# Two stage heads moved into the ends of the stages before them: the first cross-attention's and the experts'

**Trace summary.** How to read it: one execution, slowest core, us unless ns; L and a number is a source line. 1 busy time by engine, 2 the same in 40 slices (tenths; PEclk the granted TensorE clock), 3 DMA queues, 4 the chain that set the end, 5 groups by cost and what they waited for, 6 DMA issues and landing times. The chain is left out here.

```text
span 2273.1 us, 50874 instructions
## 1 busy us (share of the span) xinstructions
PE 1814.5 (80%) x16174; PEld 1326.1 (58%) x16174; DVE 1719.4 (76%) x4051; ACT 1493.4 (66%) x2635; POOL 1211.0 (53%) x1170
## 2 busy tenths in 40 slices
PE   3777777599999954545478589999959999999998
PEld 2565555366666641222255467777746777777776
DVE  5899997488889859999778468888856665666653
ACT  1788888477777755555468567777725666666665
POOL 2566666388888866878767358888840000000000
PEclk9999999699999985555589789999989999999999
DMA  5000000111111020000000000000000000000000
GB/s 145 2 1 0 0 0 2 32 24 34 22 22 33 15 95 18 0 0 0 1 1 0 12 10 6 9 6 6 1 1 1 10 9 9 0 9 9 9 9 10
DMA packets 63113, 32.44 MB, mean 14 GB/s; under 512 B 27736, under 2 KB 59568, under 8 KB 63024
## 3 DMA queue, kind: packets, MB, share of 16 engines
q1 hardware_dynamic: 60576, 30.42, 5.1%
q10 hardware_dynamic: 2448, 0.90, 0.2%
HBM read 27.12 MB, written 4.19 MB: 14 GB/s over the span
## 5 line engine op out<-in xcount | busy, mean ns | idle before, releaser
L3203 DVE SCALAR_TENSOR_TENSOR m_z<-psum,bias_col,m_hb 128x304 f32<-128x304 f32 x256 | 134.6, 532 | 145.4 <-ACT m_hb L3048 134.2
L215 POOL TENSOR_SCALAR mln_ve<-mln_mv 128x4 f32<-128x4 f32 x16 | 3.8, 237 | 432.7 <-DVE mln_mv L193 432.7
L3048 ACT ACTIVATE m_hb<-psum,bias_col 128x304 f32<-128x304 f32 x256 | 131.1, 512 | 139.6 <-PE psum L2944 137.6
L2947 PE MATMUL psum<-m_xt,w_gate 128*128 128x304 f32 x512 | 174.4, 422 | 7.6 <-DVE m_z L3203 7.2
L1438 POOL TENSOR_TENSOR x_gated<-x_score,x_gate 128x1232 f32<-128x1232 f32 x64 | 168.8, 2638 | 13.1 <-ACT x_score L1373 11.3
L2944 PE MATMUL psum<-m_xt,w_fc 128*128 128x304 f32 x512 | 174.3, 422 | 0.6 <-ACT m_xt L3040 0.6
L2956 PE MATMUL psum<-m_hid,w_proj 128*128 128x304 f32 x512 | 170.2, 419 | 0.0
L500 POOL TENSOR_SCALAR_AFFINE_SELECT a_prob<-a_prob 128x1024 f32<-128x1024 f32 x128 | 137.6, 1097 | 52.0 <-ACT a_prob L545 51.3
L1380 ACT COPY x_pT<-psum 77x512 f32<-77x512 f32 x256 | 135.8, 581 | 42.9 <-PE psum L1251 41.3
L1445 POOL TENSOR_TENSOR x_gated<-x_gated,x_rden 128x1232 f32<-128x1232 f32 x64 | 143.8, 2247 | 32.8 <-DVE x_rden L1524 27.5
L539 ACT ACTIVATE a_prob<-psum 128x1024 f32<-128x1024 f32 x128 | 129.5, 1030 | 45.5 <-PE psum L649 27.0
(11 more groups left out here) (407 smaller groups left out, 5565.9 us busy)
## 6 DMA issues: line engine op xcount, KB each, us to landing
x_ctx<-in_ctx_dram SPq DMA_DIRECT2D x32, 154.0 KB
x_mask<-in_mask_BxSxS_ik_dram SPq DMA_DIRECT2D x64, 77.0 KB, 2.6
x_resident<-in_x_dram SPq DMA_DIRECT2D x8, 512.0 KB, 7.3
out_dram<-x_resident SPq DMA_DIRECT2D x8, 512.0 KB, 3.2
x_gate<-in_fside_BxSxS_dram SPq DMA_DIRECT2D x16, 154.0 KB, 2.5
w_fc<-in_L_ffn_w_c_fc_dram SPq DMA_DIRECT2D x1, 2048.0 KB, 10.0
w_gate<-in_L_ffn_w_gate_dram SPq DMA_DIRECT2D x1, 2048.0 KB, 15.0
const<-in_const_dram SPq DMA_DIRECT2D x1, 607.0 KB, 7.5
```

The source lines that it names most:

```text
L2947: pe.matmul(psum[:, 4 + k % 2, 0:N * K], core.w_gate[:, e, f * P:(f + 1) * P], rhs, start=True, stop=True).then_inc(sem["g_ps"], PER_STEP)
L3048: act.activation(hb[:, k % 2, :], psum[:, 2 + k % 2, 0:N * K], ACT.Identity, bias=bias[:, fcb + k:fcb + k + 1]).then_inc(sem["h"], PER_STEP)
L3203: dve.scalar_tensor_tensor(out=z[:, k % 2, :], in0=psum[:, 4 + k % 2, 0:N * K], scalar=bias[:, gb + k:gb + k + 1], in1=hb[:, k % 2, :], op ...
```

**Starting point.**

| what | before |
|---|---|
| device time, median of 3 runs | 2278.32 us (2278.26 to 2285.49) |
| profiled execution: own time, span | 2274.95 us, 2273.1 us |
| mean granted TensorE clock | 0.892 of full |
| busy: TensorE, VectorE, ScalarE, GpSimd | 80%, 76%, 66%, 53% of the span |
| end of a0's last residual | 415.26 us |
| end of x1's last residual | 1688.87 us |

**Computes.**

```python
x = x + _L0_attn_ref(_layernorm(x), ...)         # 16 heads of 8, tanh softcap, causal, softmax
x = x + _L0_xattn_ref(_layernorm(x), ctx, ctx, fside, mask, ...)   # boundary 1 lies ahead of this line
x = x + _L0_ffn_ref(_layernorm(x), ...)
x = x + _L1_attn_ref(_layernorm(x), ...)
x = x + _L1_xattn_ref(_layernorm(x), ctx, ...)
x = x + _L1_ffn_ref(_layernorm(x), ...)          # boundary 2 lies ahead of this line

# _L0_xattn_ref: queries from x, keys and values from the 77 rows of context
logits = einsum('bhqd,bhkd->bhqk', q, k) / sqrt(dh) + (1 - mask) * -1e9
attn = softmax(logits) * group_prob
out = einsum('bhqk,bhkd->bhqd', attn, v) @ wo_k + wo_b

# _L1_ffn_ref: 8 experts, each row goes to its best 2, with a fixed capacity per expert
logits = einsum('btc,ce->bte', x, router_w) + router_b
top_k_logits, expert_indices = top_k(logits, 2)
pos = cumsum(one_hot, axis=0) * one_hot - 1      # place of a row in its expert's buffer
buf = zeros((E, capacity, C)).at[expert, pos].add(x)
o = silu((buf @ w_c_fc + b_c_fc) * (buf @ w_gate + b_gate)) @ w_c_proj + b_c_proj
```

**Modification.** The first boundary: the steps of x0's head for its first quad (and the statistics and half of the normalising of its second) are called from a0's last segments, through a dictionary `after` that each stage hands to the one before it. The first two quads' loads of context, mask and gate are issued during a0, so x0's small buffers lie behind a0's and no longer on top of them. `segments(..., led=True)` leaves out the opening segment; its steps stand in `run` now. The two PSUM banks PV and MISC change places.

The second boundary: the experts' statistics, normalising, router, choice of experts, places and dispatch of the first iteration are called from x1's last segments, and the counts and dispatched rows use PSUM banks 0 and 1 there. What m writes early lies on top of x1 buffers that are done by then.

The other stages are only rewritten so that each returns its steps. The diff below ignores changes of indentation.

```diff
-def segments(engine, n_quads, segment):
+def segments(engine, n_quads, segment, led=False):
...
+    if not led:
         segment(None, fixed(0), None, fixed(1))
     segment(fixed(0), fixed(1), None, fixed(2))
...
@@ l0_attention, vector @@
             if l:
                 statistics(l)
+            elif h:
+                stage.wait_x(dve, 2)
+                dve.wait_ge(core.opened, 2)
+                after["statistics"](0)
+            elif c:
+                after["statistics"](1)
...
             if p:
                 divide(p, 2)
                 divide(p, 3)
+            if c and not h:
+                after["masks"](0)
+            elif not c and not h:
+                after["values"]()
...
@@ l0_attention, gpsimd @@
             if l:
                 ln.rsqrt(pool, l)
+            elif h:
+                pool.wait_ge(core.opened, 2)
+                after["roots"](0)
+            elif c:
+                after["roots"](1)
             if p:
                 for m in range(4, NM):
                     mask(p, m)
+            if p and h and not l:
+                after["blank"]()
...
@@ l0_attention, scalar @@
             if p:
                 exp(p, 7)
+            if p and not c:
+                after["input"]()
+                after["normalise"](1, (0, 1))
...
             if l:
                 input_copy(l, c)
+            elif h:
+                act.wait_ge(core.opened, 2)
+                after["normalise"](0, (0, 1))
+            elif c:
+                after["context"]()
...
             if l:
                 queries_copy(l, 0)
+            elif h:
+                after["normalise"](0, (2, 3))
+            elif c:
+                after["keys"]((0, 1))
             if c:
                 exp(c, 6)
+            if c and not h:
+                after["keys"]((2, 3))
...
@@ l0_attention, tensor @@
             if p:
                 values(p, 6, True)
                 values(p, 7, True)
+            if p and not c:
+                after["values"]()
...
             if l:
...
                 turn_input(l)
+            elif c and not h:
+                pe.wait_ge(core.opened, 2)
+                after["context"]()
             if p:
                 turn_values(p, 3)
+            if p and not c:
+                after["queries"]()
...
             if l:
                 queries(l, 0)
+            elif c and not h:
+                after["keys"]()
             if p:
                 project(p)
...
                 keys(h, 2)
+            elif c:
+                after["input"]()
...
@@ l0_cross, tensor @@
-        first = Quad(1, 0)
+            before.last(pe, "tanh")
+            scores(first, 0, None)
+            turn_context(second, first)
+            scores(first, 1, None)
+            keys(second)
+            scores(first, 2, None)
+            turn_input(second)
+            stage.enter(pe)
+            segments(pe, N_QUADS, segment, led=True)
+
+        def lead_context():
+            before.last(pe, "kqT")
             turn_context(first, None)
-        keys(first)
-        turn_input(first)
-        segments(pe, N_QUADS, segment)
+
+        return dict(run=run, context=lead_context, keys=lambda: keys(first), input=lambda: turn_input(first),
+                    values=lambda: values_in(first), queries=lambda: queries(first, None))
...
@@ l0_cross, scalar @@
+            queries_copy(first, None)
+            context_copy(second, first)
+            normalise(second, (2, 3))
+            exp(first, 0)
+            stage.enter(act)
+            segments(act, N_QUADS, segment, led=True)
...
@@ l0_cross, gpsimd @@
+            stage.enter(pool)
             pool.memset(v[1][:], 0.0).then_inc(sem["blank"], 1)
-        segments(pool, N_QUADS, segment)
+            segments(pool, N_QUADS, segment, led=True)
...
@@ l0_cross, vector @@
+            masks(second, None)
+            before.last(dve, "x_out")
+            maximum(first, 0)
+            subtract(first, 0, None)
+            stage.enter(dve)
             dve.wait_ge(sem["blank"], 2)
-        segments(dve, N_QUADS, segment)
+            segments(dve, N_QUADS, segment, led=True)
...
@@ l1_cross, tensor @@
                 turn_second(p)
+                if c and not h:
+                    pe.wait_ge(core.opened, 6)
+                    after["input"](0)
+                elif p and not c:
+                    after["dispatch"](0)
+                    after["dispatch"](1)
...
                 turn_first(h)
+            elif c:
+                after["input"](1)
+            else:
+                after["dispatch"](2)
+                after["dispatch"](3)
...
                 queries(h)
+            elif c:
+                after["router"]()
...
+                    if not h:
+                        after["logits_read"]()
                 project(c)
+                if not h:
+                    after["places"]()
...
                 feed(p, 0)
+                if not c:
+                    after["dispatch"](4)
...
                 feed(p, 1)
+                if not c:
+                    after["dispatch"](5)
+                    after["dispatch"](6)
+                    after["dispatch"](7)
...
@@ l1_cross, scalar @@
                 context_copy(l)
+            elif c and not h:
+                act.wait_ge(core.opened, 6)
+                after["input"](0)
+            elif not c:
+                after["slots"](0)
+                after["slots"](1)
...
                 first_copy(h)
+            elif c:
+                after["input"](1)
...
@@ l1_cross, gpsimd @@
                 roots(l, 1)
+            elif h:
+                pool.wait_ge(core.opened, 6)
+                after["roots"](0)
+                after["roots"](1)
...
@@ l1_cross, vector @@
                 maximum(h, 0)
                 subtract(h, 0, c)
+            if c and not h:
+                after["choose"]()
             if c:
                 second_sum(c)
                 second_statistics(c)
+            if c and not h:
+                after["keys"]()
+                after["slots"](0)
+                after["slots"](1)
+            elif not c and not h:
+                after["slots"](4)
...
                 first_statistics(l)
+            elif h:
+                dve.wait_ge(core.opened, 6)
+                after["statistics"](0)
+                after["statistics"](1)
...
                 values_copy(l, c)
+            elif h:
+                after["normalise"](0)
+                after["normalise"](1)
+            elif c:
+                after["slots"](2)
+            else:
+                after["slots"](5)
+                after["slots"](6)
             if p:
                 normalise_third(p, 0)
                 normalise_third(p, 1)
+                if c and not h:
+                    after["slots"](3)
+                elif not c:
+                    after["slots"](7)
                 residual(p)
...
@@ moe, scalar @@
+            for n in range(2, N):
+                slots_copy(1, n, 0)
+            stage.enter(act)
...
@@ moe, vector @@
-        for s in range(STREAMS):
-            statistics(1, s)
-        for s in range(STREAMS):
-            normalise(1, s)
-        best(1)
-        choose(1)
-        finish(1)
-        keys(1)
-        for n in range(N):
-            slots(1, n)
...
@@ decoder @@
-            for stage in (prep, a0, x0, f0, a1, x1, m):
-                stage.tensor(pe)
+            prep.tensor(pe)
+            parts = [stage.tensor(pe) for stage in (a0, x0, f0, a1, x1, m)]
+            for part, after in zip(parts, parts[1:] + [None]):
+                part["run"](after)
...
             a0.follow(sp, x0)
+            x0.sync(sp, range(2))
             x0.follow(sp, f0)
-            x0.sync(sp)
+            x0.sync(sp, range(2, n_batch // QUAD))
```

More of the change, by code:

```diff
@@ L122, in sems @@
     made.update({n: stage.sem(n) for n in plain.split()})
+    stage.named = made
     return made
@@ L486, in vector, with run, segment @@
-        first = Quad(1, 0)
[L487 to L490, removed]
-        segments(dve, N_QUADS, segment)
-        dve.wait_ge(sem["x_out"], 1 + UNIT * N_QUADS)
+        def run(after):
+            stage.enter(dve)
+            def segment(c, h, p, l):
+                if l:
+                    statistics(l)
+                elif h:
[4 more added lines that the diff above has]
+                    after["statistics"](1)
+                if c:
+                    keys_copy(c, 0)
+                if p:
+                    out_copy(p, 1)
+                if h:
+                    deviations(h)
+                if c:
+                    keys_copy(c, 1)
+                if p:
+                    divide(p, 1)
+                if c:
+                    keys_copy(c, 2)
+                if h:
+                    newton(False)
+                if l:
+                    normalise(l, c)
+                if p:
+                    out_copy(p, 2)
+                if h:
+                    newton(False)
```

(336 more changed lines are left out.)

1311 lines of the change are left out of this document (585 added, 726 removed).

**Predicted.** Between two stages the kernel was taken as bound by latency, not engine throughput. Net gains of 14 and 20 us at the two boundaries gave 2278.3 - 34 = 2244 us, range 2230 to 2258.

**Outcome.** Faster: a run takes 1.3% less time than it did.

| what | before | after |
|---|---|---|
| device time, median of 4 runs | 2279.57 us (2278.26 to 2285.49) | 2249.39 us (2247.67 to 2251.51) |
| ratio, 95% interval | | 0.9869 [0.9856, 0.9882] |
| profiled execution: own time, span | 2274.95 us, 2273.1 us | 2251.51 us, 2249.8 us |
| mean granted TensorE clock | 0.892 | 0.897 |

The kernel became 30.2 us faster by the medians; 2279.57 times the interval gives 27 to 33 us. The forecast was 2244 us, so the gain came out 4 us smaller than the 34 us forecast.

A forecast was written before the change was run, and what follows sets the result against it.

The forecast's parts named there:

- The first boundary: Self-attention to first cross-attention: 19 us of head leave the path, less 5 us charged, net gain 14 us.
- The second boundary: Second cross-attention to experts: 27.7 us of statistics, routing and dispatch reduced to 0.5 us, less 7 us charged, net gain 20 us.
- The charge: Attention's last segment: context's values and queries between TensorE's chain steps, with the copy queries wait for, cost 5 us.
- the charge of 7 us: Second cross-attention's end: fuller earlier segments and routing steps hopping between VectorE and TensorE in fixed orders cost 7 us.
- The wide gap of 5.99 us: Second cross-attention's last segment: one of VectorE's wide gaps, cited beside moved work that is mostly short VectorE steps.
- The entry: Between the second cross-attention's last residual and the first expert matmul: all that remains after the change, put at 0.5 us.
- The reverse case: Both tails: inserted steps wait for other engines, adding 59 us against roughly 47 removed, about 2290 us; chance of slower 0.03.

**Why the prediction was nearly right, and which charge in it was too small.**

The main cause of the gain is that the two heads, chains of short dependent steps, no longer run alone between the stages. From the last residual of the self-attention to the first one of the cross-attention it took 65.5 us before and 45.0 after; from the last residual of the second cross-attention to the experts' first it took 93.0 and 67.7. The ends of the stages that took in the work grew by 4.8 and 13.7 us. Net that is 15.69 + 11.55 = 27.2 us in the two traces and 30.2 us by the medians, ratio 0.9869 [0.9856, 0.9882]. With the first boundary changed alone the kernel took 2263.76 us, with the second alone 2270.52, where the kernel before took 2279.72: each removal pays by itself.

- **The first boundary, forecast as 19 us removed less 5 us of growth, 14 us net: right, with 20.5 - 4.8 = 15.7.** The chain from the residual to the scores was read off the trace before, and it left the path. The charge was for the moved matmuls that now stand in TensorE's order in the attention's last chain. The sum of the growth is that size, but in part by luck: 3.2 us of it lie between the last two residuals, where these matmuls stand, and 1.5 us between the 13th and the 14th, ahead of them. One thing was missed on the good side: the moved matmuls ran at the full clock in the attention's end (values 1.10 instead of 1.99 us, queries 1.10 instead of 2.04), where TensorE was busy 8.22 of 13.4 us and granted 1.00, while in the head alone it was busy 7.50 of 18 us and granted 0.50.
- **The gain there is not the earlier loads.** In the head before, TensorE waited 6.59 us for the context, so the loads, which the change also issues earlier, could have been the cause. With the second boundary changed and only these loads moved early, the kernel took 2271.68 us, against 2270.52 us with the second boundary alone, and the scores came 1.1 us earlier. One GpSimd step took 2.93 instead of 0.23 us in that profile; without that it would be some 3.8 us (an estimate). Behind the loads the rest of the chain, normalising, turning, values and queries, is still to be done after the last residual.
- **The second boundary, forecast as 27.7 us of head less 0.5 for the entry and 7 of growth, 20 us net: the mechanism was right, the charge of 7 us was too small, and 11.6 us remained.** The second cross-attention's end grew by 13.7 us. The prediction looked at VectorE's gaps, where the work would fit, and named the fixed orders without pricing them. One place in TensorE's order cost 5.8 us: the turning of the experts' normalised rows stood ahead of the feed-forward's first layer, and VectorE normalised those rows only at the end of its segment. TensorE waited 5.89 and 1.75 us there, and that layer started 9.51 us behind the step ahead of it instead of 1.44. With the turnings and the router placed later and nothing left out, the distance was 1.44 us again, the growth 7.9 us, close to the 7 charged, and the kernel took 2245.12 us.
- **The other 7.9 us of that growth were not taken apart by a run.** VectorE's added work is the same in the kernel with the turnings later, so it may be the larger part of the growth. The traces point to it for 3.9 us: from the 13th to the 14th residual VectorE was busy 17.0 of 19.2 us before and 21.2 of 23.1 us after. The wide gap of 5.99 us on which the prediction leaned lies in the last segment, between the 15th and the 16th residual; there the time even fell by 1.0 us.
- **The entry, put at 0.5 us, took more.** From the last residual to the first expert matmul it is 1.41 us, because the last dispatch slot on VectorE stands directly ahead of the residual. Up to the experts' first residual 1.1 us more were lost, and the first expert matmuls ran at half the clock (1.38 instead of 0.78 us for two); that the one is the price of the other is likely, not shown.
- **The reverse case, in which the ends grow by more than the heads give back, did not come**: 18.6 us of growth stand against 45.8 us.

**What to carry to other kernels.**

A step that is moved into an earlier stage should be placed where its input is ready by the trace, not where the order has a free slot: here one early wait in TensorE's order held up what stood behind it and cost 5.8 us. When pricing such a move, go through each inserted step and ask what it waits for at that place, and take an engine's free time segment by segment: where VectorE had a gap of 5.99 us, the added steps cost nothing, while two residuals earlier, where it was busy 17.0 of 19.2 us, 4.2 us of added work came with 3.9 us of growth. To judge a change of 1% in a kernel whose runs vary by half as much, cut the traces at the last event ahead of the change and the first behind it.

**What the runs showed of the hardware that was not expected.**

- The attention's loop takes mostly about 20.9 or about 23.2 us from one residual to the next, in an order that differs from one kernel's profile to another's (the first four before: 23.17, 20.86, 20.87, 23.17; after: 23.25, 23.17, 20.87, 21.42). The granted clock was 0.92 in the short quads measured and 0.93 in the long ones, so it is not the granted clock. The 13th residual ended between 365.92 and 371.89 us in six profiles, and so a part of the spread between profiles lies ahead of every step that was changed. What sets it stays open.
- VectorE's normalising of the experts' eight sequences, eight instructions, took 4.06 us, while four of the same kind took 1.10 us directly behind it; GpSimd's product of 2.25 us began during the former. One of the eight took 2.33 us, the shortest 0.28. In the kernel before, four took 3.07 us beside such a product, and one of them 2.36 us. The Trainium skill's page "SBUF — State Buffer", section "SBUF: two separate sides", says that the two engines share a pair of ports that one of them holds for a whole instruction. The trace agrees in size, with one VectorE instruction about as long as the product; which of the two held the ports, and whether the normalising is of the kind that needs the pair, no row shows.
